# Spacing the weight loads of the key/query projection passes over a second token chunk and the next first one

## The chip, the cores and the metric

The kernel runs on all 8 cores of one Trainium2 chip, each core on its own 1024 tokens for the feed-forward part and on 1024 tokens for the attention part, with no exchange between cores inside the launch. The metric is device time in microseconds of the slowest core, as the median of the runs.

## The reference, cut to what matters

One layer: a layer norm, linear attention with random features, a gated feed-forward network with a Walsh-Hadamard transform, and a gated residual.

```python
xn = _layernorm(x)
q = (xn @ Wq.T + bq)   # 16 heads of 128;  k = (xn @ Wk.T + bk), 8 heads;  v = (xn @ Wv.T + bv)
q, k = rope(q), rope(k)
def _softmax_kernel(x, R):
    n = jnp.sqrt(jnp.sum(x * x, axis=-1, keepdims=True))
    p = jnp.einsum('...d,ed->...e', x / jnp.maximum(n, 1e-06), R)
    return jnp.concatenate([jnp.sin(p), jnp.cos(p)], axis=-1) / math.sqrt(F)
kv = einsum(kp, v); out = einsum(qp, kv)          # heads are mixed token by token
s = out @ Wo.T + bo
g = silu(fwht(silu(xn @ W1.T) * (xn @ W3.T)) @ W2.T)
return x + s * g
```

The change lies in the part that makes k, q and v; the feed-forward part behind it is not touched.

## The kernel before, in words

All five engines run one hand-written program each, held together by semaphores. The attention part is a loop over steps `gs` from 0 to 63, which every engine walks in its own order.

Steps 0 to 47 are **units** of `project` (L574 to L585): 24 heads (8 of k, 16 of q) by two chunks of 512 tokens. They go in three passes of eight heads. Pass i takes its eight heads with the first chunk (units 16i to 16i+7) and then with the second (units 16i+8 to 16i+15). Each unit is 16 matmuls of 128x512 over one head's weights, 128x2048 in bf16. The weights come from HBM in fp32 and are cast on the way, by one DMA for a head that GpSimd (POOL) issues into one of eight slots of the tile W (L483). So a head's slot is read twice, in two units that lie eight apart, and is free after the second. Steps 48 to 63 are **values** (`value`, L587 to L603): 16 matmuls each of normalised tokens against two halves of Wv. Values 0 to 7 read the loads 24 to 27 (slots 0 to 3), values 8 to 15 the loads 28 to 31 (slots 4 to 7). From step 58 the scores and from step 59 the mixing of heads (L650) run beside the values.

The other work on a unit u: ScalarE evicts it (QB, SQ) at step u+1. TensorE sums the squares (`norm2`, step u+1) and, at step u+2, rotates it by two matmuls of QC and QS, which VectorE makes at step u+1. For each group of eight units VectorE, ScalarE and VectorE again make the reciprocal norms NM (reciprocal on L1058, at step 8b+10 for group b). SyncE (SP) writes them to the small HBM tensor RD (L389) and reads each unit's row back, spread over 128 partitions, into one of three buffers BC (L393). Unit y's BC is used by `phase(y)` on VectorE at step y+13 (L1021 to L1023), **ahead of** `rope_cos` (QC) of unit y+12 in VectorE's order, so a BC that lands late holds up the work on newer units too. SP's program also loads the token tiles XT for the feed-forward part (L368, 1 MB each, six of them inside the unit loop, after the BC of y = 9, 13, ... 29) and, once the norms of the last group are there, alternates one BC with four DMAs VS<-VT that re-lay one value (`turn_value`, L379). TensorE's first mixing matmul waits for the VS of value 8.

On POOL the loop over `gs` is: the weight load of the step, then at every fourth step from 16 the reciprocal deviation RS of one token tile (L489 and L491, which wait for VectorE's statistics). `s_pj >= gs` means that unit gs-1 has been computed.

Of the kernel before, what the change touches and what calls it, by code (L numbers as in the profile page):

```python
# [28 lines left out]
NUNIT = NH * 2  # L29
NV = 16  # L30
NSTEP = NUNIT + NV
LAG = 13
NBC = 3
ATT_FILL_STEP = {3: 4, 4: 5, 6: 6, 7: 7}
NPAIR = 32
SCORE_STEP, MIX_STEP = 58, 59
# [4 lines left out]
RING = 8  # L41
# [3 lines left out]
def unit(u):  # L45

    b, x = divmod(u, 8)
    return b, x, (b // 2) * 8 + x, b % 2
# [59 lines left out]
def build_program():  # L108
# [38 lines left out]
    def sb(name, shape, dt, at=None):  # L147
        return (at or ctx).enter_context(nc.sbuf_tensor(name, shape, dt))

    def sem(name):  # L150
        return ctx.enter_context(nc.semaphore(name))
# [3 lines left out]
    d_w = [sem(f"d_w{i}") for i in range(RING)]  # L155
    d_rd, d_bc = sem("d_rd"), [sem(f"d_bc{i}") for i in range(NBC)]
    d_v = [sem(f"d_v{i}") for i in range(4)]
# [60 lines left out]
    AM = QB + SQ + QC + QS  # L218
    BC = [sb(f"BC{i}", [128, 512], F32, actx) for i in range(NBC)]
    TF = sb("TF", [128, 512], F32, actx)  # L220
# [40 lines left out]
    def slot_of(n):  # L261

        if n < N_UP:
            return n % RING
        return (n - N_UP) % 6 if n < N_W2 else (4, 5, 2, 3, 0, 1, 6, 7)[(n - N_W2) % RING]
# [3 lines left out]
    def wslot(n, lo, size):  # L269
        base = slot_of(n) * 2048 + lo  # L270
        return W[:, base:base + size]
# [17 lines left out]
    def t_made(k, g, z):  # L289
        return 8 * g + {1: 1, 2: 3, 4: 5, 3: 7}[k] + z  # L290
# [67 lines left out]
    def sync_program(sp):  # L358
# [26 lines left out]
        for y in range(NUNIT):  # L385
            b, x, n, c = unit(y)
            if x == 0:
                sp.wait_ge(s_hi, b + 1)
                sp.dma_start(RD[b, :, :], NM[0:8, :]).then_inc(d_rd, 16)  # L389
                sp.wait_ge(d_rd, 16 * b + 16)  # L390
            if y >= NBC:
                sp.wait_ge(s_r, y - NBC + 1)
            sp.dma_start(BC[y % NBC][:, :], bass.AP(RD, y * 512, [[0, 128], [1, 512]])).then_inc(d_bc[y % NBC], 16)  # L393
            if y >= 9 and (y - 9) % 4 == 0 and y < 33:
# [64 lines left out]
    def pool_program(g):  # L459
        g.dma_start(IDENT[:, :], IDENTD.ap()).then_inc(d_id, 16)  # L460

        def rotation_constants():
            for dst, src in [(COS[:, :], COSD.ap()), (SIN[:, :], SIND.ap()), (BAND[:, :], BANDD.ap()),
                             (RT[:, :], RTD.ap()), (RTS[:, :], RTSD.ap())]:
                g.dma_start(dst, src).then_inc(d_rot, 16)

        def late_constants():
            for dst, src in [(MASK[:, :], MASKD.ap()), (H128[:, :], H128D.ap()),
                             (BVB[:, :], bass.AP(BVD, 0, [[0, 128], [1, 1024]]))]:
                g.dma_start(dst, src).then_inc(d_cst, 16)  # L470

        def load(n):
            if n < N_V:
                src, j = WKQ, n
            elif n < N_WO:
                src, j = WV, n - N_V
            elif n < N_UP:
                src, j = WO, n - N_WO
            elif n < N_W2:
                src, j = W13, n - N_UP  # L480
            else:
                src, j = W2, n - N_W2
            g.dma_start(wslot(n, 0, 2048), bass.AP(src, j * 128 * 2048, [[2048, 128], [1, 2048]])  # L483
                        ).then_inc(d_w[slot_of(n)], 16)

        def rstd(tile):
            c = tile % 2
            g.wait_ge(s_st, tile + 1)
            g.tensor_tensor(RS[:, c:c + 1], MV[:, 2 * c + 1:2 * c + 2], PHASE[:, 3:4], op=ALU.add).then_inc(s_ve, 1)  # L489
            g.wait_ge(s_ve, tile + 1)  # L490
            g.tensor_tensor(RS[:, c:c + 1], RS[:, c:c + 1], PHASE[:, 2:3], op=ALU.pow).then_inc(s_rs, 1)  # L491

        g.wait_ge(d_cst32, 32)
        rstd(0)
        load(0)
        rotation_constants()
        rstd(1)
        load(1)
        rstd(2)
        load(2)  # L500
        rstd(3)
        load(3)
        load(4)
        for tile in range(4, 8):
            rstd(tile)
            if tile < 7:
                load(1 + tile)
        late_constants()
        for gs in range(NSTEP):
            if 1 <= gs <= NUNIT:  # L510
                b, x, n, c = unit(gs - 1)
                if c == 1:
                    g.wait_ge(s_pj, gs)
                    load(n + RING)
            if 16 <= gs < 48 and gs % 4 == 0:
                rstd(8 + (gs - 16) // 4)
            if gs in (56, 58, 60, 62):
                g.wait_ge(s_pj, gs)
                load(N_WO + (gs - 56) // 2)
            if gs == 50:  # L520
                g.wait_ge(s_tr, 32)
                g.dma_start(BOB[:, :], bass.AP(BOD, 0, [[0, 128], [1, DM]])).then_inc(d_bo, 16)
        g.wait_ge(s_pj, NSTEP)
        g.wait_ge(d_v[3], 64 * (NV // 4))
        for n in range(N_WO + 4, N_WO + 8):
            load(n)
        for n in range(N_WO + 8, N_UP + 6):
            g.wait_ge(s_wo, 8 * ((n - 8 - N_WO) // 4 + 1))
            load(n)
        for n in range(N_UP + 6, N_W2):  # L530
            pair, h, z = (n - 6 - N_UP) // 4, (n - 6 - N_UP) // 2 % 2, n % 2
            if h == 0:
                g.wait_ge(s_tw, t_made(4, pair, z))
                g.wait_ge(s_pr, MADE[pair, z, A12B21])
            else:
                g.wait_ge(s_pr, max(MADE[pair, z, S3T3], MADE[pair, z, S4B22]))
            load(n)
        for z in range(2):
            g.wait_ge(s_tw, t_made(4, NPR - 1, z))
            g.wait_ge(s_pr, MADE[NPR - 1, z, A12B21])  # L540
            load(N_W2 + z)
        for i in range(2):
            for z in range(2):
                g.wait_ge(s_pr, max(MADE[LATE[i], z, S3T3], MADE[LATE[i], z, S4B22]))
                load(N_W2 + 2 + 2 * i + z)
        g.wait_ge(s_pr, NPROD)
        for i in range(6, 8):
            load(N_W2 + i)
        for n in range(N_W2 + 8, N_W2 + NQUAD):
            g.wait_ge(s_wl, n - 8 - N_W2 + 1)  # L550
            load(n)


    def tensor_program(t):
        def fill(tile, half):
            f = tile * 2 + half
            if f < 16:
                bank = PT[f % 2]
                if f >= 2:
                    t.wait_ge(s_tc, f - 1)  # L560
            else:
                bank = PT[0]
                t.wait_ge(s_tc, f)
            if half == 0:
                t.wait_ge(s_xn, tile + 1)
            for i in range(8):
                k = half * 8 + i
                ins = t.transpose(bank[:, i * 128:(i + 1) * 128],
                                  XN[tile % 2][:, k * 128:(k + 1) * 128], IDENT[:, :])
            ins.then_inc(s_tr, 1)  # L570
# [88 lines left out]
        def attend_out(q, ms):  # L659

            if q == 0 and ms[0] == 0:
                t.wait_ge(s_va, NV - 1)
            if q == 1 and ms[0] == 0:
                t.wait_ge(s_va, NV)
            if q == 2 and ms[0] == 0:
                t.wait_ge(s_am, NPAIR)
            if q == 6:
                t.wait_ge(s_me, NPAIR)
            for m in ms:
                if q < 3 and (m % 2 == 0 or m == ms[0]):  # L670
                    t.wait_ge(s_me, 4 * (m // 2) + 4)
                if q == 0 and m % 4 == 0:
                    t.wait_ge(*w_landed(N_WO + m // 4))
                ins = t.matmul(P[WB[q]][:, :], MIXT[:, m * 1024 + q * 128:m * 1024 + q * 128 + 128],  # L674
                               wslot(N_WO + m // 4, (m % 4) * 512, 512), start=(m == 0), stop=(m == 15))
            if ms[-1] == 15:
                ins.then_inc(s_wo, 1)
# [5 lines left out]
        for gs in range(NSTEP + NTAIL):  # L683
# [10 lines left out]
            else:  # L694
                for i in range(4):
                    pair_work(i)
                    for q, ms in BESIDE[gs - NSTEP][i]:
                        attend_out(q, ms)
            if gs in ATT_FILL_STEP:
                fill(ATT_FILL_STEP[gs], 0)  # L700
                fill(ATT_FILL_STEP[gs], 1)
            if 0 <= gs - 1 < NUNIT:
# [135 lines left out]
    def scalar_program(a):  # L838
# [53 lines left out]
        for gs in range(NSTEP + NTAIL):  # L892
            if 0 <= gs - 1 < NUNIT:
                take(gs - 1)
            if gs - 1 in ATT_FILL_STEP:
                copy_fill(ATT_FILL_STEP[gs - 1], 0)
                copy_fill(ATT_FILL_STEP[gs - 1], 1)
            if 0 <= gs - 3 < NUNIT:
# [97 lines left out]
    def vector_program(v):  # L996
# [22 lines left out]
        def phase(y):  # L1019
            b, x, n, c = unit(y)  # L1020
            v.wait_ge(d_bc[y % NBC], 16 * (y // NBC + 1))  # L1021
            v.wait_ge(s_ue, y + 1)
# [312 lines left out]
    with nc.Block() as blk:  # L1335
        blk.sync(sync_program)
        blk.gpsimd(pool_program)
        blk.scalar(scalar_program)
        blk.vector(vector_program)
        blk.tensor(tensor_program)  # L1340
# [97 lines left out]
```

## Time and profile before

| | us |
|---|---|
| median of 3 runs | 1709.94 (1707.98 to 1997.04) |
| profiled execution | 1704.52 |
| span of its slowest core (core 0) | 1703.0 |
| spans of the eight cores | 1690.6 to 1703.0 |
| TensorE busy on core 0 | 1646.5 (97%) |
| DMA, mean busy share of the 16 engines: GpSimd's queue, SP's queue | 44.6%, 14.0% |

All rows are of core 0 unless a group says otherwise, and times within a row are counted from the span's start. A row of the timeline has the start, the length, the engine, the line, what is written and read and how many instructions are merged; the square bracket is the engine's idle time ahead of it and what ended that. SPq is SyncE's sequencer as it issues a DMA.

### The profile page before, as it was taken

To read this page: it belongs to the slowest core of one execution; us is meant where nothing else is said; L and a number is where in the kernel's file an instruction comes from. 1 tells how busy PE (TensorE), PEld (TensorE's weight loads), DVE (VectorE), ACT (ScalarE), POOL (GpSimd) and SP (SyncE) were. 2 spreads that over 40 slices of the span, in tenths; PEclk is the share of its full clock that TensorE was granted. 3 is DMA by queue.
4 is the path that set the end of the run, shared out by engine and by line. 5 is a ranking of instruction groups with operands and counts; after the bars stand their busy time and mean duration, and the time that the engine had idled before them with its cause. 6 is when DMAs were issued, how large, how long until landed. Compare 5 with 4: busy or idle time off the path is not lost.

```text
span 1703.0 us, 24160 instructions; the slowest of 8 cores (1690.6 to 1703.0 us)
## 1 busy us (share of the span) xinstructions
PE 1646.5 (97%) x7824; PEld 758.2 (45%) x7824; DVE 951.3 (56%) x1556; ACT 460.6 (27%) x755; POOL 149.5 (9%) x286
## 2 busy tenths in 40 slices
PE   4999898899999999999999999999989999999997
PEld 2444443544444444444444444444434444444443
DVE  3667877542345646656566654765485453533532
ACT  2567662400133333333333333333310000100101
POOL 2101010000000000000000000000011000000000
PEclk9999999999999999999999999999999999999999
DMA  9877788375554545455446445564499494674801
GB/s 210 181 140 168 175 161 132 62 139 102 108 98 76 87 86 85 85 111 97 78 77 128 76 85 88 85 121 75 76 203 189 87 194 74 126 147 77 189 8 62
DMA packets 77689, 193.58 MB, mean 114 GB/s; under 512 B 17616, under 2 KB 26064, under 8 KB 75520
## 3 DMA queue, kind: packets, MB, share of 16 engines
q0 software_dynamic: 36000, 127.42, 44.6%
q1 hardware_dynamic: 41568, 64.62, 14.0%
q8 instruction: 67, 1.10, 0.3%
q14 instruction: 54, 0.44, 0.1%
HBM read 300.69 MB, written 16.61 MB: 186 GB/s over the span
## 4 chain that ended last, share of the span: by engine, by line
PE 85%; DMA 7%; DVE 3%; SPq 2%; issue 2%; ACT 1%; POOL 0%; DVEq 0%; ACTq 0%; POOLq 0%
PE p L773 45%; PE p L805 25%; PE p L720 5%; PE p L582 4%; DMA BC<-RD 3%; PE p L674 2%; PE p L734 2%; SPq L379 1%; DMA W<-WKQ 1%; DMA RD<-NM 1%; PE p L598 1%; DVE NM L1058 1%; DMA QX<-XATT 1%; DMA XT<-XATT 0%; PE p L650 0%
## 5 line engine op out<-in xcount | busy, mean ns | idle before, releaser
L773 PE MATMUL p<-XNTF,W 128*128 128x512 bf16 x2040 | 465.9, 379 | 0.0
L805 PE MATMUL p<-W2T,U 128*128 128x512 bf16 x1568 | 365.3, 379 | 4.2 <-DVE W2T L1239 2.5
L773 PEld LDWEIGHTS p<-XNTF,W 128*128 128x128 bf16 x2040 | 199.5, 98 | 240.6
L805 PEld LDWEIGHTS p<-W2T,U 128*128 128x128 bf16 x1568 | 153.2, 98 | 189.9 <-issue 5.5
L773 PE MATMUL p<-XS,W 128*128 128x512 bf16 x1024 | 236.7, 379 | 0.0
L582 PE MATMUL p<-XNTA,W 128*128 128x512 bf16 x768 | 176.2, 383 | 4.5 <-ACT XNTA L847 3.5
L773 PEld LDWEIGHTS p<-XS,W 128*128 128x128 bf16 x1024 | 100.2, 98 | 120.8
L1238 DVE TENSOR_TENSOR W2T<-W2P 128x1024 bf16<-128x1024 bf16 x64 | 44.3, 692 | 193.0 <-PE p L805 191.2
L1183 DVE TENSOR_TENSOR SNX<-SNX,p 128x512 f32<-128x512 f32 x62 | 42.6, 687 | 173.4 <-PE p L773 171.9
L980 ACT ACTIVATE SIL<-p 128x512 bf16<-128x512 f32 x32 | 19.1, 597 | 425.4 <-PE p L805 409.5
L483 POOL DMA_DIRECT2D W<-W x128 | 67.6, 529 | 743.9 <-PE p L773 672.4
L805 PE MATMUL p<-W2T,UF 128*128 128x512 bf16 x480 | 129.7, 379 | 0.0
L582 PEld LDWEIGHTS p<-XNTA,W 128*128 128x128 bf16 x768 | 75.0, 99 | 94.4 <-issue 9.3
L1200 DVE TENSOR_TENSOR U<-SIL,p 128x512 bf16<-128x512 bf16 x64 | 43.9, 685 | 118.7 <-PE p L773 118.7
L1176 DVE TENSOR_TENSOR W<-W 128x1024 bf16<-128x1024 bf16 x160 | 104.1, 683 | 1.0 <-PE p L773 1.0
L912 ACT CAST U<-p 128x512 bf16<-128x512 f32 x128 | 75.0, 586 | 90.3 <-PE p L734 90.3
L1211 DVE TENSOR_TENSOR U<-U 128x1024 bf16<-128x1024 bf16 (+1 forms) x144 | 90.7, 630 | 12.7 <-ACT U L912 4.6
L925 ACT COPY p<-p 128x512 f32<-128x512 f32 x64 | 36.5, 570 | 224.1 <-PE p L773 224.1
L1212 DVE TENSOR_TENSOR U<-U 128x1024 bf16<-128x1024 bf16 (+1 forms) x144 | 89.9, 624 | 0.0
L720 PE MATMUL p<-W,MIXT 128*128 128x512 bf16 x384 | 83.0, 379 | 0.0
L805 PEld LDWEIGHTS p<-W2T,UF 128*128 128x128 bf16 x480 | 47.0, 98 | 56.6
L598 PE MATMUL p<-W,XNTA 128*128 128x512 bf16 x256 | 62.3, 391 | 4.1 <-DVE VT L1067 4.1
(104 smaller groups left out, 1527.2 us busy)
## 6 DMA issues: line engine op xcount, KB each, us to landing
W<-W POOLq DMA_DIRECT2D x128, 512.0 KB, 6.7
W<-W2Q POOLq DMA_DIRECT2D x64, 512.0 KB, 8.5
W<-WKQ POOLq DMA_DIRECT2D x24, 512.0 KB, 10.1
BC<-RD SPq DMA_DIRECT2D x48, 256.0 KB, 6.4
XT<-XFFN SPq DMA_DIRECT2D x8, 1024.0 KB, 8.6
W<-WO POOLq DMA_DIRECT2D x16, 512.0 KB, 10.6
XR<-XFFN SPq DMA_DIRECT2D x32, 256.0 KB, 22.5
OUT<-XR SPq DMA_DIRECT2D x32, 256.0 KB, 4.6
```

The costliest lines, as they stand in the source:

```text
L483: g.dma_start(wslot(n, 0, 2048), bass.AP(src, j * 128 * 2048, [[2048, 128], [1, 2048]])).then_inc(d_w[slot_of(n)], 16)
L582: ins = t.matmul(P[2 + u % 2][:, :], wslot(n, k * 128, 128), free(XNTA, c * 4 * DM + k * 128, (DM, 4), (1, 128), row=NK * TOK), start=(k = ...
L598: ins = t.matmul(P[2 + gs % 2][:, :], XNTA[:, tt * DM + k * 128:tt * DM + k * 128 + 128], wslot(n, (k % 4) * 512, 512), start=(k == 0), st ...
L720: ins = t.matmul(P[WB[r]][:, :], MIXT[:, m * 1024 + r * 128:m * 1024 + r * 128 + 128], wslot(n, (m % 4) * 512, 512), start=(m == 0), stop= ...
L773: ins = t.matmul(P[b][:, :], w, x_part(p, k), start=(k == 0 and p in (A11B11, S1T1)), stop=(k == 7), skip_group_check=True)
L805: ins = t.matmul(P[DB[tt]][:, :], rows, W2T[i % 4][:, hi * 512:hi * 512 + 512], start=(i % 16 == 0 and hi == 0), stop=(i % 16 == 15 and hi ...
L912: a.copy(u_home(2 * g + h, tc * 512, 512), P[6 + w % 2][:, :]).then_inc(s_he, 1)
L1176: v.tensor_tensor(out, one, two, op=ALU.subtract).then_inc(s_tw, 1)
L1200: v.tensor_tensor(u_home(a, tc * 512, 512), SIL[w % 2][:, :], other[:, :], op=ALU.mult).then_inc(s_gate, 1)
L1211: v.tensor_tensor(U[:, spare * TOK + lo:spare * TOK + lo + size], one, two, op=ALU.add).then_inc(s_bf, 1)
L1212: v.tensor_tensor(two, one, two, op=ALU.subtract).then_inc(s_bf, 1)
L1238: v.tensor_tensor(free(W2T[i % 4], 0, (1024, 2), (1, 512), row=2048), lo, up, op=ALU.add)
```

## The change

In pass i the load for slot x used to be issued at step 16i+9+x, one for each unit of the second chunk, as soon as its slot was free. Now a table gives the step, counted from 16i+8, for each of the eight loads: 1, 3, 4, 6, 7, 9, 10, 12 in the first two passes and 1, 3, 4, 6, 8, 10, 12, 14 in the last. So three loads of each of the first two passes move into the first chunk of the next pass (steps 17, 18, 20 and 33, 34, 36), and the last pass has loads at steps 41, 43, 44, 46, 48, 50, 52 and 54, the last four among the values. What is loaded, into which slot and in which order stays.

```diff
+PACE = ((1, 3, 4, 6, 7, 9, 10, 12), (1, 3, 4, 6, 7, 9, 10, 12), (1, 3, 4, 6, 8, 10, 12, 14))
...
         for gs in range(NSTEP):
-            if 1 <= gs <= NUNIT:
-                b, x, n, c = unit(gs - 1)
-                if c == 1:
+            for i in range(3):
+                if gs - 16 * i - 8 in PACE[i]:
                     g.wait_ge(s_pj, gs)
-                    load(n + RING)
+                    load(8 * (i + 1) + PACE[i].index(gs - 16 * i - 8))
             if 16 <= gs < 48 and gs % 4 == 0:
                 rstd(8 + (gs - 16) // 4)
```

Only POOL's order changes. These are GpSimd's instructions from the last setup DMA (BVB) to the third RS of the loop, in the kernel before; WKQ are the weights of k and q, "x8" is eight loads in a row:

```order
L470 DMA BVB<-BV 128x1024
L483 DMA W<-WKQ 128x2048 x8
L489 TENSOR_TENSOR RS<-MV,PHASEs 128x1
L491 TENSOR_TENSOR RS<-RS,PHASEs 128x1
L489 TENSOR_TENSOR RS<-MV,PHASEs 128x1
```

And the same stretch in the changed kernel, where line numbers are two higher:

```order
L472 DMA BVB<-BV 128x1024
L485 DMA W<-WKQ 128x2048 x5
L491 TENSOR_TENSOR RS<-MV,PHASEs 128x1
L493 TENSOR_TENSOR RS<-RS,PHASEs 128x1
L485 DMA W<-WKQ 128x2048 x3
L491 TENSOR_TENSOR RS<-MV,PHASEs 128x1
```

Three of the eight loads now stand behind the RS of step 16. The second place is GpSimd's way into the values (WV are the value weights, BOB a bias, WO the output weights), before:

```order
L483 DMA W<-WV 128x2048 x4
L489 TENSOR_TENSOR RS<-MV,PHASEs 128x1
L491 TENSOR_TENSOR RS<-RS,PHASEs 128x1
L483 DMA W<-WV 128x2048 x4
L522 DMA BOB<-BO 128x2048
L483 DMA W<-WO 128x2048 x16
```

and changed:

```order
L485 DMA W<-WV 128x2048 x3
L491 TENSOR_TENSOR RS<-MV,PHASEs 128x1
L493 TENSOR_TENSOR RS<-RS,PHASEs 128x1
L485 DMA W<-WV 128x2048 x3
L523 DMA BOB<-BO 128x2048
L485 DMA W<-WV 128x2048 x2
L485 DMA W<-WO 128x2048 x16
```

Two of the WV loads (steps 52 and 54) now come behind BOB, that is, while SP is issuing its VS transfers.

## Rows read from the trace of the kernel before

**Rows 1.** Windows: us, engine busy (x instructions) each, clock, DMA share, GB/s: feed-forward part.
```profile
445.40:1248.40 803.00, 801.05 (x3711) 362.81 (x3709) 475.16 (x759) 257.34 (x446) 69.61 (x132) 1.00 0.52 92
```

**Rows 2.** Windows: second chunk of pass 0, first and second of pass 1.
```profile
78.00:110.50 32.50, 32.50 (x152) 14.74 (x151) 15.35 (x30) 18.67 (x30) 3.90 (x8) 1.00 0.90 149
110.50:146.00 35.50, 34.70 (x186) 16.53 (x185) 32.96 (x61) 25.25 (x40) 1.83 (x4) 1.00 0.54 147
146.00:179.00 33.00, 33.00 (x174) 15.58 (x172) 23.29 (x41) 23.29 (x36) 5.75 (x12) 1.00 0.93 179
```

**Rows 3.** TensorE's timeline: every stall of step 16 and later in this part.
```profile
118.94 0.38 PE L612 MATMUL p<-SQ,BANDs 128*128 128x512 bf16 x1 [0.80 <-ACT SQ L858]
...
180.51 0.38 PE L619 MATMUL p<-QC,RTs 128*128 128x512 bf16 x1 [0.53 <-DVE QS L1046]
...
182.71 0.61 PE L568 MATMUL pt<-IDENTs,XN 128*128 128x128 bf16 x8 [1.61 <-ACT XNTF L847]
...
193.08 0.38 PE L612 MATMUL p<-SQ,BANDs 128*128 128x512 bf16 x1 [2.21 <-ACT SQ L858]
...
260.62 3.61 PE L598 MATMUL p<-W,XNTA 128*128 128x512 bf16 x16 [1.81 <-DVE VT L1067]
266.56 26.77 PE L598 MATMUL p<-W,XNTA 128*128 128x512 bf16 x116 [2.33 <-DVE VT L1067]
...
303.50 0.58 PE L650 MATMUL p<-QB,VS 128*128 128x256 bf16 x2 [5.84 <-DMA VS<-VT]
```

**Rows 4.** DMA BC<-RD, issue to landing: first the first chunk (115 to 147).
```profile
DMA to landing us min/median/max: 3.1/4.5/6.3
```

**Rows 5.** The same for the second chunk (147 to 180), with who waited for it.
```profile
  DVE BC L1023: 9.8, 3
...
DMA to landing us min/median/max: 7.9/9.9/16.4
```

**Rows 6.** Weight loads of WKQ issued in that second chunk: issue to landing.
```profile
DMA to landing us min/median/max: 6.8/10.8/13.2
```

**Rows 7.** Weight loads of WV (221 to 254): count, then issue to landing.
```profile
L483 POOL DMA_DIRECT2D W<-WV x8: 527/532/740, 221.2 to 249.8; - x8
...
DMA to landing us min/median/max: 8.1/9.3/11.0
```

**Rows 8.** Token tiles XT (120 to 222): count, first and last issue, issue to landing.
```profile
L368 SPq DMA_DIRECT2D XT<-XFFN x6: 384/386/663, 126.0 to 213.8; - x6
...
DMA to landing us min/median/max: 6.9/7.4/14.4
```

**Rows 9.** TensorE's timeline: units 19, 23 and 45, and value 0.
```profile
119.60 3.62 PE L582 MATMUL p<-XNTA,W 128*128 128x512 bf16 x16
...
136.90 3.62 PE L582 MATMUL p<-XNTA,W 128*128 128x512 bf16 x16
...
237.43 3.62 PE L582 MATMUL p<-XNTA,W 128*128 128x512 bf16 x16
...
250.21 3.62 PE L598 MATMUL p<-W,XNTA 128*128 128x512 bf16 x16
```

**Rows 10.** VectorE's timeline: reciprocal of the last group.
```profile
260.39 3.33 DVE L1058 RECIPROCAL NM<-NM 8x512 f32<-8x512 f32 x1
```

**Rows 11.** Core 7, the fastest: its value 0 and its reciprocal of that group.
```profile
245.42 3.62 PE L598 MATMUL p<-W,XNTA 128*128 128x512 bf16 x16
...
253.03 3.34 DVE L1058 RECIPROCAL NM<-NM 8x512 f32<-8x512 f32 x1
```

**Rows 12.** SP's timeline: VS issues of one value, without and with a weight load started.
```profile
266.41 2.60 SPq L379 DMA_DIRECT2D VS<-VT  x4
...
283.19 2.47 SPq L379 DMA_DIRECT2D VS<-VT  x4
...
286.39 5.13 SPq L379 DMA_DIRECT2D VS<-VT  x4
```

**Rows 13.** GpSimd's timeline: the load beside the last of them.
```profile
286.11 0.53 POOL L483 DMA_DIRECT2D W<-WO  x1 [30.11 <-PE p L598]
```

**Rows 14.** Core 7: the same two things, a load and the VS issues that it falls into.
```profile
277.09 0.53 POOL L483 DMA_DIRECT2D W<-WO  x1 [25.88 <-PE p L598]
...
276.19 2.42 SPq L379 DMA_DIRECT2D VS<-VT  x4
```

## The prediction, made before the changed kernel ran

> **What bounds the kernel now.** I read the page's busy shares first: TensorE is busy nearly all the time, and in the 803 us of the feed-forward part its idle time is 2.0 us [rows 1]. The change issues nothing there. So whatever it gains or loses must come from TensorE's stalls in the attention part, and it shifts the rest as a block. Next I took windows by chunk [rows 2]. The DMA engines are 0.90 and 0.93 busy in the second chunks, where one weight load is issued for each unit of a little over 4 us, and 0.54 in the first chunk between them. TensorE's timeline then gives what can be won: the stalls of 0.80, 0.53, 1.61 and 2.21 us ahead of the values, 5.15 us in all, and 1.81, 2.33 and 5.84 us among the values [rows 3]. The first four name VectorE or ScalarE as the one waited for, but those are late themselves: a BC transfer takes 4.5 us (median) to land in the first chunk and 9.9 us, at worst 16.4, in the second, where VectorE waits 9.8 us for three of them [rows 4, 5]. VectorE runs the old unit's phase ahead of the new unit's rotation, so its wait passes on to QC and QS, to the eviction, and to TensorE, two or three units later.
>
> The last part is another chain. The 5.84 us at 303.50 end with a VS transfer. SP issues these at a pace of 3.2 us a value (283.19 to 286.39: 2.5 us of VS and one BC) from the moment that the last group's norms are there: reciprocal at 260.39, first VS at 266.41 [rows 10, 12]. TensorE produces a value in some 3.5 us (16 of the 116 matmuls that took 26.77 us, a little stretched), started earlier, and is ahead by the 5.84 us [rows 3]. So the mixing starts a fixed time after that reciprocal. What the kernel gains is how much earlier the reciprocal comes, less what makes SP slower after it. The stalls of 1.81 and 2.33 us lie beside this chain and give nothing by themselves.
>
> **The change, part by part.**
>
> *Removed: three of eight loads from each second chunk.* A load occupies the engines for some 3 us: 240 loads and little else make up the 44.6% of 1703 us, 760 us / 240 = 3.2 us. Three fewer in 33 us take 0.29 off a share of 0.93, which leaves 0.64, near the first chunk's 0.54, where BC lands in 4.5 us. In the first chunk the share rises by as much, 0.54 + 9.6/35.5 = 0.81, below the 0.90 at which BC is slow. The mean over both is 0.73, so no backlog should last. I expect BC in 5 to 7 us in both, and the stalls ahead of the values gone: -5.15 us. Bounds: 0, if 0.81 delays BC as 0.93 does, and -5.15 if nothing stalls.
>
> *The reciprocal relative to value 0.* On core 0 it starts 260.39 - 250.21 = 10.2 us after value 0. On core 7 it is 253.03 - 245.42 = 7.6 us, with hardly a late BC [rows 9 to 11]. The load of step 47 is gone and that of step 48 stays, so core 0 should come near core 7: -2.6 us, bounds 0 and -2.6.
>
> *Added: two WV loads (steps 52 and 54) while SP issues VS.* The row that shows such a pair is the WO load at 286.11: the four VS issues beside it took 5.13 us where 2.47 is normal, 2.66 us more [rows 12, 13]. On core 7 the same load at 277.09 fell into VS issues of 2.42 us, no more than normal [rows 14]. So a load costs SP between 0 and 2.66 us, and two cost 0 to 5.3. I take the middle, 1.35 each: +2.7 us. SP is the bound here, so that all counts.
>
> *Weights that come later.* The eighth load of a pass is issued at step 20, after unit 19 (119.60 + 3.6 = 123.2), and unit 23 wants it at 136.90: 13.7 us [rows 9]. The slowest load of the crowded chunk took 13.2 [rows 6]. The tightest ahead of the values is load 27 of step 46: issued after unit 45 at 241.0, wanted twelve matmuls into value 0, at 250.21 + 2.6 = 252.8, so 11.8 us against at most 11.0 for WV [rows 7]. Both hold with less traffic beside them. Load 31 of step 54 has two values and twelve matmuls, 2 x 3.5 + 2.6 = 9.6 us, and a load takes 9.3 at the median and 11.0 at worst [rows 7]. It may hold TensorE 1.5 us, which the 5.84 us of waiting for VS cover; with that cover gone it would cost these 1.5 us. I take 0. The loads of steps 17 and 18 now wait for the RS of step 16 on POOL, which may cost them about a unit out of more than four. That is hidden in the same slack. The load itself takes POOL 0.53 us as before, and RS behind it waits for VectorE anyway.
>
> *The sum* against the profiled span of core 0: 1703.0 - 5.15 - 2.6 + 2.7 = 1697.95, call it -5 us. The other cores have less to lose: core 7 already spans 1690.6 us, so the slowest core should then be near 1698 us. The profiled execution was 1704.5 us, 5.4 us under the median of 1709.9, and I carry the difference over: 1709.9 - 5 = **1705 us**. For this forecast alone: all gains and no cost give -7.75 us, 1702; half the gains and the full cost give -3.9 + 5.3, 1711. Its own range is 1701 to 1709.
>
> A rule of the Trainium skill speaks against the change. The page "DMA: Bandwidth & Descriptors", section "Queues, rings and completion order", says that each DMA engine goes round-robin over the queues that have work, a packet at a time. By that rule a BC transfer on SP's queue shares with one weight load however many more wait behind it: about twice its idle 3.1 us, 6.2 us, before and after the change, and the sum would be 0. The trace shows 9.9 us at the median and 16.4 at worst [rows 5], so depth or load does matter, and the measurement decides; but the rule keeps a rival alive.
>
> **The rivals.**
>
> *The delay only moves.* A weight load took 6.8 us at least in a crowded chunk [rows 6] and the new spacing is one unit and two units in turn, 4 and 8 us, so one is still under way nearly always, now over twelve units instead of eight. If a BC is slow whenever it shares the engines with one load, each is slowed a little and the total lateness stays: 1710 us, no change. For it speaks that both queues serve the same 16 engines. Against it: BC took from 7.9 to 16.4 us with loads at 4.1 us, a spread that a single shared load does not make [rows 5].
>
> *Collisions with the token tiles, ending slower.* Six XT of 1 MB are issued between 126.0 and 213.8; they land in 7.4 us at the median and 14.4 in the worst case [rows 8]. That worst one stands just ahead of the stalls of 0.53 and 1.61 us at 180 to 183, and the next ahead of the 2.21 us [rows 3]; both were issued among weight loads. The moved loads (steps 17 to 20 and 33 to 36) fall beside two more of the six. If each collision costs about 2.2 us of TensorE whatever the spacing, four cost 8.7 instead of 5.15: 1709.9 + 3.5 = 1713 us. It decides as soon as a collision costs more than 1.3 us (5.15 / 4) with nothing gained at the reciprocal. Against it: the share of 0.81 leaves room that 0.93 does not.
>
> *SP is slowed more.* Step 50's load also reaches into the VS issues; three at 2.66 us are 8.0, against 7.75 gained: 1710 us, no change. Core 7's row speaks against it [rows 14].
>
> *Late weights.* If the pass's eighth load, next to an XT, takes 14.4 us as that XT did, each pass stalls by 1 us, and load 27 by as much: 3 us of the 5 come back, 1708 us.
>
> **How the numbers follow.** The forecast has 0.52, the delay that only moves 0.20, SP slowed more 0.08, late weights 0.08, collisions 0.12. The range goes from 1698, the best case of 1702 less 4 us for the spread of runs (two of those shown lie 2 us apart) and for what is overlooked on the gain's side, to 1712, which holds the rivals at 1708 and 1710 and leaves out most of the collisions. Within 2% (34 us, about what a measurement of this kernel can tell from no change) lie all cases: all stalls of the part together are 15 us. So 0.98 for within 2%, and 0.01 on either side.
>
> **What would show it.** In the changed profile: the DMA share of the first chunk near 0.8 and of the second near 0.65; BC landing in 5 to 7 us in both; no stall of TensorE from 118 to 193 us; the last reciprocal some 7.6 us after value 0; VS issues of more than 3 us at two values; TensorE still waiting for VS ahead of the mixing, by 4 to 7 us. A wait of the projection for W<-WKQ or W<-WV, or BC above 8 us in the first chunk, would make it wrong.

## The result and the profile after

The changed kernel takes 1702.8 us at the median of its 8 runs, against 1708.6 us at the median of 8 runs of the kernel before. The ratio of the fast runs is 0.9969, with a 95% interval of 0.9955 to 0.9983: 5.3 us (2.9 to 7.7) less. In some executions, of every kernel here, one die is granted a lower clock and the time is some per cent longer; ratios leave these out, medians hold them. The second set of runs of the same kernel, `e5_changed_again` below, gave 0.9975 (0.9966 to 0.9984). The profiled execution has core 1 as its slowest, 1700.4 us; the cores lie between 1689.7 and 1700.4.

The same windows on core 0 as in [rows 2]:

```profile
78.00:110.50 32.50, 32.50 (x152) 14.76 (x151) 17.88 (x33) 18.71 (x30) 2.21 (x5) 1.00 0.78 134
110.50:146.00 35.50, 35.50 (x190) 17.05 (x188) 31.94 (x59) 26.35 (x41) 4.31 (x10) 1.00 0.78 162
146.00:179.00 33.00, 33.00 (x179) 15.96 (x177) 27.01 (x48) 24.04 (x38) 3.48 (x6) 1.00 0.93 174
```

TensorE is busy all through these three. The DMA share has evened out between the second chunk of pass 0 and the first of pass 1, but the second chunk of pass 1 is as full as before. The landings of BC, and who waited, in the chunks of [rows 4, 5]; first the first chunk:

```profile
  DVE BC L1024: 2.7, 1
...
DMA to landing us min/median/max: 3.8/7.1/11.0
```

and the second:

```profile
  DVE BC L1024: 3.8, 3
...
DMA to landing us min/median/max: 7.9/9.0/11.7
```

The median of the second chunk fell only from 9.9 to 9.0 us; the worst fell from 16.4 to 11.7, and VectorE waits 3.8 us where it waited 9.8. The first chunk pays with 7.1 instead of 4.5 us, 11.0 at worst.

TensorE's timeline on the slowest core, core 1, from the values on, and VectorE's last reciprocal there and on core 0:

```profile
244.88 3.62 PE L599 MATMUL p<-W,XNTA 128*128 128x512 bf16 x16
...
258.58 10.52 PE L599 MATMUL p<-W,XNTA 128*128 128x512 bf16 x48 [1.65 <-DVE VT L1068]
274.17 16.23 PE L599 MATMUL p<-W,XNTA 128*128 128x512 bf16 x68 [5.07 <-DVE VT L1068]
298.52 0.58 PE L651 MATMUL p<-QB,VS 128*128 128x256 bf16 x2 [3.80 <-DMA VS<-VT]
```

```profile
252.49 3.34 DVE L1059 RECIPROCAL NM<-NM 8x512 f32<-8x512 f32 x1 [0.25 <-ACT NM L880]
```

```profile
251.20 3.34 DVE L1059 RECIPROCAL NM<-NM 8x512 f32<-8x512 f32 x1 [0.24 <-ACT NM L880]
```

Value 0 starts at 244.88 us and the reciprocal 7.6 us after it. The mixing starts 46.0 us after the reciprocal. Before the change it was 43.1 us on core 0 (303.50 - 260.39, [rows 3, 10]) and 39.9 us on this core 1. SP's and GpSimd's timelines on core 1 show where that went:

```profile
255.90 0.29 SPq L391 DMA_DIRECT2D RD<-NM  x1
262.83 0.32 SPq L395 DMA_DIRECT2D BC<-RD  x1
263.36 3.75 SPq L381 DMA_DIRECT2D VS<-VT  x4
...
271.30 3.13 SPq L381 DMA_DIRECT2D VS<-VT  x4
...
281.68 2.43 SPq L381 DMA_DIRECT2D VS<-VT  x4
```

```profile
253.59 0.53 POOL L485 DMA_DIRECT2D W<-WV  x1 [8.56 <-PE p L599]
254.11 0.54 POOL L523 DMA_DIRECT2D BOB<-BO  x1
262.74 0.53 POOL L485 DMA_DIRECT2D W<-WV  x1 [8.09 <-PE p L599]
269.64 0.53 POOL L485 DMA_DIRECT2D W<-WV  x1 [6.38 <-PE p L599]
```

In the kernel before (core 0) the small RD transfer of the last norms was answered in 2.1 us:

```profile
263.79 0.29 SPq L389 DMA_DIRECT2D RD<-NM  x1
265.89 0.32 SPq L393 DMA_DIRECT2D BC<-RD  x1
```

Now it takes 6.9 us, with the load of step 50 and BOB issued 2.3 and 1.8 us ahead of it. Everything of SP's behind it, the VS transfers too, starts that much later.

The wait ahead of the mixing has a second price. TensorE's windows of the kernel before on core 0, around the mixing at 303.50:

```profile
300.50:307.30 6.80, 3.80 (x14) 1.91 (x15) 0.82 (x2) 1.15 (x2) 0.00 (x0) 0.50 0.29 60
```

The granted clock, the third number from the end, is 0.50 there, the lower of its two levels (1.2 GHz and not 2.4). All eight cores have such a stretch, of 3.4 or 6.8 us, at this wait of 3.0 to 6.6 us, before and in the changed kernel.

One core in one execution says little here, as the cores differ by 10 us. So all runs are set side by side in stages. Each number is the median over the eight cores of the profiled execution, read from the timelines, and one execution of a kernel can differ from the next by a microsecond or two in a stage. The columns are: TensorE's idle time between 78 us and value 0; the start of value 0; from there to the last reciprocal; from the issue of the last RD to the first BC that waits for it; from the first VS issue of SP to its first of value 8; the start of the mixing.

| run | ratio to before (95%) | idle | value 0 | to reciprocal | RD | VS 0 to 8 | mixing |
|---|---|---|---|---|---|---|---|
| before | 1 | 4.20 | 249.3 | 9.0 | 2.0 | 27.2 | 299.9 |
| the change | 0.9969 (0.9955-0.9983) | 0.14 | 244.6 | 7.6 | 5.2 | 28.1 | 296.1 |
| e5_changed_again | 0.9975 (0.9966-0.9984) | 0.00 | 243.4 | 7.6 | 5.4 | 28.1 | 294.7 |
| e1_first_two | 0.9972 (0.9961-0.9983) | 0.00 | 243.7 | 9.2 | 2.2 | 27.2 | 293.8 |
| e2_last_only | 1.0016 (1.0006-1.0027) | 6.14 | 249.5 | 7.6 | 5.0 | 28.0 | 301.6 |
| e3_bob_late | 0.9973 (0.9961-0.9985) | 0.74 | 243.5 | 7.6 | 3.2 | 27.8 | 293.8 |
| e6_last_after_norms | 0.9981 (0.9972-0.9990) | 0.00 | 242.8 | 7.6 | 2.0 | 32.5 | 297.1 |
| e7_vs_split | 0.9948 (0.9934-0.9962) | 0.00 | 243.6 | 7.6 | 3.7 | 20.6 | 288.3 |
| e9_all_split | 0.9969 (0.9952-0.9985) | 0.00 | 244.4 | 7.6 | 3.6 | 21.9 | 291.0 |
| e10_before_split | 0.9973 (0.9955-0.9991) | 4.18 | 251.0 | 8.5 | 3.1 | 22.0 | 294.3 |
| e4_half_loads | none | 0.40 | 244.6 | 7.6 | 2.0 | 26.5 | 292.8 |
| e8_narrow_xt | none | 3.53 | 247.9 | 7.6 | 3.3 | 27.1 | 297.1 |

### The profile page after: what moved, and what is told of

Read it like the earlier page. It is cut to its first block, busy times and chain, and to the rows that moved or that the text cites. A ratio compares the mean times of both kernels' runs of the same rounds, so it can differ in the third digit from the quotient of the medians.

```text
span 1700.4 us, 24160 instructions; the slowest of 8 cores (1689.7 to 1700.4 us)
## 1 busy us (share of the span) xinstructions
PE 1648.8 (97%) x7824; PEld 759.4 (45%) x7824; DVE 951.2 (56%) x1556; ACT 460.9 (27%) x755; POOL 150.0 (9%) x286
## 4 chain that ended last, share of the span: by engine, by line
PE 91%; DMA 4%; DVE 2%; SPq 1%; issue 1%; ACT 0%; POOL 0%; DVEq 0%; ACTq 0%; POOLq 0%
PE p L774 45%; PE p L806 26%; PE p L583 9%; PE p L721 5%; PE p L675 2%; PE p L735 2%; PE p L599 1%; DMA W<-WKQ 1%; SPq L381 1%; DMA QX<-XATT 1%; DMA XT<-XATT 1%; PE p L613 1%; PE p L620 1%; PE p L621 1%; DMA BC<-RD 0%
```

## The experiments

**The first two passes alone.** The last pass goes back to one load per unit.

```diff
-PACE = ((1, 3, 4, 6, 7, 9, 10, 12), (1, 3, 4, 6, 7, 9, 10, 12), (1, 3, 4, 6, 8, 10, 12, 14))
+PACE = ((1, 3, 4, 6, 7, 9, 10, 12), (1, 3, 4, 6, 7, 9, 10, 12), (1, 2, 3, 4, 5, 6, 7, 8))
```

> The new spacing in passes 0 and 1 alone; the last pass issues its loads one per unit of its second chunk, as before. Theory A (BC transfers land sooner in the first two passes, and the last pass's spacing pays with a longer way from the last reciprocal to the mixing): value 0 starts as in the changed kernel (median over cores near 245 us), the reciprocal 9 us after it, the mixing 40 us after that as before and not 43; about 1702 us, the same as the changed kernel. Theory B (the gain is made at the last reciprocal, so in the last pass): 1708 us. A rival, that the delays only move to the first chunks: value 0 near 249 us and 1708 us.

Measured: 1700.7 us, ratio 0.9972, the whole gain of the change. The mixing starts 0.9 to 2.4 us earlier than in the two profiles of the changed kernel, but the times can't be told apart. Value 0 starts at 243.7 us, the reciprocal comes 9.2 us later, and the mixing 40.9 us after that, which is theory A in each stage. SP's timeline of core 0 in this run has the RD transfer answered in 2.0 us:

```profile
256.90 0.29 SPq L391 DMA_DIRECT2D RD<-NM  x1
258.91 0.32 SPq L395 DMA_DIRECT2D BC<-RD  x1
```

**The last pass alone.**

```diff
-PACE = ((1, 3, 4, 6, 7, 9, 10, 12), (1, 3, 4, 6, 7, 9, 10, 12), (1, 3, 4, 6, 8, 10, 12, 14))
+PACE = ((1, 2, 3, 4, 5, 6, 7, 8), (1, 2, 3, 4, 5, 6, 7, 8), (1, 3, 4, 6, 8, 10, 12, 14))
```

> The new spacing in the last pass alone. Theory A: value 0 starts as before (median near 249 us), the reciprocal 7.6 us after it, the mixing some 43 us after the reciprocal; together no gain, 1708 us. Theory B: most of the gain, 1703 us.

Measured: 1707.8 us against 1705.9, ratio 1.0016 (1.0006 to 1.0027), so this part of the change makes the kernel slower by itself, by 2.7 us (1.0 to 4.6). It brings the reciprocal 1.4 us nearer to value 0 and then loses 3.0 us at RD and 0.8 us at the VS issues; in this profile the idle time ahead of the values, which it does not touch in passes 0 and 1, was 1.9 us longer as well, though value 0 starts only 0.2 us later. The waits of TensorE up to 245 us on its slowest core are those of the kernel before:

```profile
PE p L613 <- ACT SQ L859: 2.2, 1, 2.2
PE p L620 <- DVE QS L1047: 2.0, 2, 1.3
PE pt L569 <- ACT XNTF L848: 1.6, 1, 1.6
```

**BOB out of the way.** In the changed kernel the bias load moves behind the last of the loop's loads.

```diff
-            if gs == 50:
+            if gs == 62:
                 g.wait_ge(s_tr, 32)
                 g.dma_start(BOB[:, :], bass.AP(BOD, 0, [[0, 128], [1, DM]])).then_inc(d_bo, 16)
```

> The changed kernel with the bias load BOB moved from step 50 to step 62, behind the norms. If the RD transfer of the last norms lands late because load 29 and BOB are ahead of it (6.9 us on core 1), RD lands in some 4 us, the mixing starts 2 to 4 us earlier, and the time is 1700 us. If the load of step 50 alone makes RD late, or SP's issues are what is slow, no change from the changed kernel, 1703 us.

Measured: RD answered in 3.2 us instead of 5.2, and the mixing at 293.8 us, 2.3 us earlier than in the first profile of the changed kernel, of which 1.1 are already there at value 0. Of the 3.2 us that RD lost, BOB beside the load accounts for 2.0, and the load of step 50 alone for 1.2. The time is 1699.7 us with a ratio of 0.9973, which can't be told from the changed kernel's: the effect is shown in the stage, not in the time.

**Half the bytes, same places.** In the kernel before, the 24 loads of the loop fetch half their columns, so the weights are partly old ones.

```diff
-            g.dma_start(wslot(n, 0, 2048), bass.AP(src, j * 128 * 2048, [[2048, 128], [1, 2048]])
+            size = 1024 if RING <= n < N_WO else 2048
+            g.dma_start(wslot(n, 0, size), bass.AP(src, j * 128 * 2048, [[2048, 128], [1, size]])
```

> The kernel before, one load per unit of each second chunk, but the 24 loads of the loop fetch only the first 1024 of 2048 columns; the other half of these weights is left as it was. If a BC is slow because more weight bytes are asked for than the engines move in a unit's time, BC lands in 5 to 6 us in the second chunks and all stalls ahead of the values go: value 0 near 244 us, about 1700 us. If sharing with one load under way is what counts, whatever the backlog, BC still takes 6 us and more and at least half of the stalls stay: 1706 us.

Measured: idle time ahead of the values 0.40 us at the median, value 0 at 244.6, mixing at 292.8, and the lowest time 1693.99 us. Its median of four executions is 1842 us, too few for a ratio; in the profiled one cores 4 and 5 were granted 0.81 of the clock, but from 306 us on, behind these stages. The weights' bytes therefore make the stalls, with every load at its old place. But BC did not land in 5 to 6 us: the means over the cores' groups of eight were 7.1 and 8.3 us in the second chunks of passes 0 and 1, against 8.4 and 10.1 before and 7.3 and 8.4 in the changed kernel. In the second chunk of pass 1 the slowest of the eight took 12.9 us (median over the cores), where it was 16.0 before and 10.0 in the changed kernel. So BC need not land in 5 to 6 us for the stalls to go.

**Token tiles.** The rival of collisions, tried in the kernel before: the six XT of the loop are cut to a quarter (the statistics then read old columns for the rest).

```diff
+            size = 512 if tile >= 10 else DM
-            sp.dma_start(XBUF[b][:, :],
-                         bass.AP(src, (tile % 8) * 128 * DM, [[DM, 128], [1, DM]])
+            sp.dma_start(XBUF[b][:, :size],
+                         bass.AP(src, (tile % 8) * 128 * DM, [[DM, 128], [1, size]])
```

> The kernel before with the six XT loads of the unit loop cut to 512 of 2048 columns (the statistics then read old columns for the rest). If the stalls ahead of the values come from collisions of XT with the weight loads, they go (0 to 1 us in place of 4.2 at the median over cores) with the weight loads as dense as before. If the dense weight loads do it alone, at least 3 us stay.

Measured: 3.5 us of idle time stay at the median; the slowest core of the profile still spans 1704.7 us. The worst core in the same window has

```profile
PE p L613 <- ACT SQ L859: 5.3, 2, 4.7
PE p L620 <- DVE QS L1047: 0.4, 1, 0.4
```

The stalls behind the late eviction are as long as ever, up to 4.7 us where 2.9 was the longest before. The one at the XNTF fill, 1.61 us in [rows 3], stood on five of the eight cores before and stands on two here. So the tiles' size has a part in where TensorE stalls, and is not the cause of the stalls. BC took only 8.2 us (mean of eight) in the second chunk of pass 1, no more than in `e4_half_loads`, where nearly all stalls went. What differs is the RD transfer ahead of it, 7.8 us here and 6.2 there; the account of the prediction comes back to it.

**The changed kernel again,** as a measure for the next two.

> The changed kernel itself, beside the next two on one chip. 0.997 of the time before; the last reciprocal 7.6 us after value 0, RD answered in some 5 us.

Measured: 1700.7 us, 0.9975. Its stages are those of the first profile within 1.5 us.

**The last pass split around the norms.** Passes 0 and 1 as changed; nothing of GpSimd's is under way when the last norms go out.

```diff
-PACE = ((1, 3, 4, 6, 7, 9, 10, 12), (1, 3, 4, 6, 7, 9, 10, 12), (1, 3, 4, 6, 8, 10, 12, 14))
+PACE = ((1, 3, 4, 6, 7, 9, 10, 12), (1, 3, 4, 6, 7, 9, 10, 12), (1, 2, 3, 4, 11, 12, 13, 14))
...
-            if gs == 50:
+            if gs == 62:
```

> Passes 0 and 1 spaced; in the last pass loads 24 to 27 one per unit (steps 41 to 44), loads 28 to 31 at steps 51 to 54, behind the RD transfer, and BOB at step 62. Theory: nothing of GpSimd's is under way when the last norms go out, so the reciprocal comes 7.6 us after value 0 and RD takes 2.0 us; four loads beside the VS issues cost SP 0.45 us each, 1.8 us, by what two cost in the changed kernel. Sum: 1.5 us better than with the first two passes alone at the reciprocal, 1.8 us worse behind it, 1700 us. Rival: loads in the values cost SP up to 2.7 us each, as one did in the kernel before, and the time is 1706 us.

Measured: 1703.4 us, 0.9981. The stages ahead came out as expected (7.6 us, RD 2.0 us), but the four loads cost SP 32.5 - 27.2 = 5.3 us, 1.3 us each and not 0.45. SP's timeline on core 0, whose loads were issued at 256.40, 261.67, 265.11 and 268.57 us, has every kind of its DMAs held:

```profile
257.36 3.48 SPq L381 DMA_DIRECT2D VS<-VT  x4
...
268.99 2.76 SPq L395 DMA_DIRECT2D BC<-RD  x1
271.85 4.69 SPq L381 DMA_DIRECT2D VS<-VT  x4
276.63 0.54 SPq L395 DMA_DIRECT2D BC<-RD  x1
277.27 2.49 SPq L381 DMA_DIRECT2D VS<-VT  x4
```

A BC that takes SP 0.54 us to issue took 2.76 us, four VS 4.69 in place of 2.49. Four loads 3 to 5 us apart cost 1.3 us each here, two some 7 us apart cost 0.45 each in the changed kernel. That closeness sets the price is not shown: a single load cost 2.66 us on core 0 of the kernel before and nothing on core 7 [rows 12, 14].

**VS transfers from two engines.** The first two passes as in `e1_first_two`, and ScalarE, which is idle for most of the values, issues half of the VS transfers.

```diff
-            for j in range(4):
+            for j in range(2):
                 sp.dma_start(bass.AP(VS, ...
...
+        def turn_rest(v):
+            hf, tt = divmod(v, 8)
...
+            a.wait_ge(s_va, v + 1)
+            for j in range(2, 4):
+                a.dma_start(bass.AP(VS, (hf * 4 + j) * 16 * 64 * 128 + tt * 8 * 128, [[64 * 128, 16], [1, 1024]]),
+                            bass.AP(VT[v % 4], j * 128, [[512, 128], [1, 128]])
+                            ).then_inc(d_v[v % 4], 16)
         for gs in range(NSTEP + NTAIL):
+            if 0 <= gs - NUNIT - 2 < NV:
+                turn_rest(gs - NUNIT - 2)
```

> The first two passes spaced, and the four VS transfers of a value issued half by SP and half by ScalarE. Theory: SP's pace of issuing is what the mixing waits for (3.2 to 3.5 us a value), so with half the issues the way from first VS to that of value 8 falls from 27 us to TensorE's own 8 x 3.5 less its lead, the mixing starts some 5 us earlier and the time is 1696 us. Rival: VS is slow in the DMA engines and not in the issuing, then the mixing starts as late as before and the time is 1701 us.

Measured: 1696.4 us, ratio 0.9948 (0.9934 to 0.9962), 9 us less than before and the best of the study. The mixing starts at 288.3 us, 5.5 us earlier than without the split. SP's timeline on its slowest core, core 0, shows that SP is no longer the bound; it waits for the values between its issues (1.84 us, from 273.81 + 1.19 to 276.84):

```profile
273.81 1.19 SPq L381 DMA_DIRECT2D VS<-VT  x2
276.84 0.33 SPq L395 DMA_DIRECT2D BC<-RD  x1
277.26 1.19 SPq L381 DMA_DIRECT2D VS<-VT  x2
280.30 0.33 SPq L395 DMA_DIRECT2D BC<-RD  x1
```

The way from SP's first VS to that of value 8 falls from 27.2 to 20.6 us, as expected: the first values are ready when SP comes to them, the later ones come at TensorE's own pace of 3.5 us. On seven of the eight cores TensorE doesn't wait at all ahead of the mixing, and no core is granted less than the full clock there. From the start of the mixing to the first matmul of the feed-forward part it takes 58.1 us, where it took 58.7 in the kernel before with such a stretch on every core. RD takes 3.7 us here and 3.1 in `e10_before_split`, against 2.2 and 2.0 without the split; ScalarE's VS transfers are under way ahead of it, and were not separated as the reason. The Trainium skill's page "DMA: Bandwidth & Descriptors", section "Issuing engines are not separate DMA queues", says that starting DMAs on several engines only saves the sequencer's time, which is usually small relative to the DMA itself. Here it saves just that, and it was the bound: the four VS and one BC of a value took SP 3.2 us.

**The same split with the last pass spaced as well** (and BOB at step 62), and **with dense loads throughout.**

> The changed kernel (all three passes spaced) with BOB at step 62 and the VS transfers split between SP and ScalarE. Theory: once SP's issuing does not bound the values, the last pass's later loads cost nothing behind the reciprocal, and RD's late landing delays only the BC of the last group; the mixing starts about 44 us after value 0, as in e7_vs_split, and the time is 1696 us, the same as e7. Rival: the loads beside the values still delay VS or BC, and TensorE waits 2 to 4 us more: 1699 us.

> The kernel before, dense loads in all passes, with nothing but the VS transfers split. If the two gains are independent (stalls ahead of value 0, and SP's pace behind it), the median core's value 0 stays near 249 us and the mixing starts some 44.5 us later, near 294: 5 to 6 us gained from 1706, 1700.5 us, and the spacing adds its 4 to 5 us to that in e7. If most of the spacing's gain was at the reciprocal, this alone comes to 1697 us, within 1 us of e7.

Measured: `e9_all_split` 0.9969 and `e10_before_split` 0.9973, on one chip. The first falls to its rival. RD takes 3.6 us, as in `e7_vs_split`, so it isn't the difference. The loads beside the values now delay the landing of VS itself, and TensorE waits for it, here on core 0 of that run:

```profile
PE p L651 <- DMA VS<-VT: 5.8, 3, 4.3
```

against 3.1 us in `e7_vs_split`; at the median over the cores it is 6.4 against 0.7 us. With the waits come stretches at a granted clock of 0.50, on all eight cores of `e9_all_split` and one of `e7_vs_split`. The mixing starts 2.6 us later, and from there to the first matmul of the feed-forward part it takes 64.7 us instead of 58.1. The second says that spacing and splitting are two gains that add: 0.0028 for the spacing of two passes, 0.0027 for the split, together 0.0055, and 0.0052 was measured for both. The three were run on three chips and each is known to 0.0011 to 0.0018, so this agrees with a sum and does not prove one. Its stages are near those expected: 4.18 us idle ahead of the values as in the kernel before, value 0 at 251.0 us where 249 was written, the mixing 43.2 us after it where 44.5 was.

## Why the prediction was right, and where it was not

The forecast of 1705 us, 5 us less, lies beside the measured 5.3 us (interval 2.9 to 7.7), and the kernel moved the way that was forecast. Two of its steps were off all the same, and that the total came so near is in part luck.

**What bounds.** TensorE's stalls in the attention part were the only place, and a fixed way from the last reciprocal to the mixing decided what they are worth. Right: the mixing starts 3.8 us earlier at the median, and the rest of the kernel follows to within 1 us.

**Removed loads.** The stalls ahead of the values went from 4.20 to 0.14 us at the median, nearly as written; three cores keep 0.3 to 2.3 us of them between 118 and 193 us. Value 0 starts 4.8 us earlier. The rest beyond the 4.1 is not idle time of this stretch. A part is the granted clock: four cores had a stretch at 0.50 between 180 and 195 us before, one has it now.

The reasons were only partly right. The share was to fall to 0.64 in the second chunk and rise to 0.81 in the first; it is 0.78 and 0.93 in the second chunks of passes 0 and 1, and 0.78 in the first. The 3.2 us for a load were right, the three fewer loads were not. In the second chunk of pass 1 (146 to 179 us, core 0) GpSimd's queue moved 3.26 MB before and 2.62 MB now, at 0.52 MB a load 6.2 and 5.0 loads, because the dense loads were still landing when the chunk was over. That took its share from 64.3% to 52.3%. SP's queue made up for it, 27.4% to 40.1% for 2.59 and 3.09 MB, a longer time for each byte.

BC was to land in 5 to 7 us in both; it takes 7.1 us at the median in the first chunk and 9.0 in the second of core 0. The prediction's own sign of being wrong, BC above 8 us in the first chunk, was there in the slowest transfers (11.0 us) and cost no stall. What vanished are the worst ones, 16.4 to 11.7 us. `e4_half_loads` shows the cause to be the bytes asked for in a unit's time.

The working also left out the RD transfer of this chunk, which all eight BC behind it wait for. It took 7.0 us at the median over the cores before, and takes 2.4 now. Added to the mean landing of the eight BC it orders the stalls better than BC does alone. Over the eight cores of all twelve profiled executions, TensorE's waits between 150 and 200 us are 0.0 us on the 32 cores where this sum is under 11 us, 0.4 at the mean on the 28 from 11 to 14.5, 2.6 on the 15 from 14.5 to 16, and 4.7 on the 21 above. No run changed RD alone, so this is a close relation and not a proof. In exchange RD rose from 2.2 to between 5.1 and 5.5 us in the first chunks of passes 1 and 2, where two loads were issued just ahead of it, and where no stall came of it.

**The reciprocal.** 7.6 us after value 0 on all cores, as written; 2.6 us of gain on core 0, as the sum had it, and 1.4 at the median. `e1_first_two` shows that it is the last pass's spacing that gives it.

**Two loads beside VS, +2.7 us.** This term was mis-sized: from 27.2 to 28.1 us, 0.9 us at the median, 0.45 for a load. And the step left something out: the RD transfer, which every VS of SP's waits for. It went from 2.0 to 5.2 us, 3.2 us on the path. The working named step 50's load as near the VS issues (a rival) and did not ask what it and BOB do to a 16 KB transfer ahead of them. The two together are 4.1 us where 2.7 were written.

**The sum.** At the median over the cores: value 0 -4.8, reciprocal -1.4, RD +3.2, VS issues +0.9, from the VS issue of value 8 to the mixing -0.7, in all -2.8 us. Medians don't add exactly: that of the mixing moved by -3.8, that of the spans by -2.8 (1698.65 to 1695.83), and by -4.0 in the second profile. The forecast of -5 us was the sum for core 0 alone, which was to come to 1698 us. Core 0 had -6.6 at value 0, -2.6 at the reciprocal, +3.6 at RD, 0.0 in the VS issues and -1.2 behind them, and spans 1695.8 us, 7.2 less. The slowest core is now core 1 with 1700.4 us, 2.6 less than the slowest before. So a larger gain and a larger cost than written, on other cores than written, came near the measured 5.3.

**Late weights, 0.** Right: no core of the changed kernel has TensorE waiting for a W load from 78 us on. In `e9_all_split` one core does, for 0.4 us.

**The wait ahead of the mixing** was to be 4 to 7 us. It is 3.6 to 6.6 us over the cores and 3.9 at the median, at the lower end. That it comes with a lower granted clock was not in the working. Not foreseen is the stall of 5.07 us at 274: VectorE can't write a fifth value before the first one's VS has landed, so TensorE, now further ahead of SP, is held there too. It is off the path, since SP decides.

**The rivals.** "The delay only moves" is refuted in passes 0 and 1: `e1_first_two` has no idle time left at the median, and 2.9 us on its worst core. The round-robin rule that the prediction takes from the Trainium skill (page "DMA: Bandwidth & Descriptors", section "Queues, rings and completion order") would have made the sum 0 as applied there; the first chunk's BC, 5.8 us at the median over cores now, is near its 6.2, the dense chunk's 10.1 before is not. "Collisions" is refuted by `e8_narrow_xt`, and by the changed kernel, where they became more and the stalls went. "SP is slowed more" is what the last pass does, through RD more than through the issues: alone it costs 2.7 us.

What stays open is why BC takes 7 to 8 us even with half the bytes; three of them are issued at once at the head of a group and share the queue, which was not tried apart. Nor was it tried to keep the loads away from the RD transfers alone, the last one or that of each chunk.

## What to carry to other kernels

Spacing loads pays where short transfers with a deadline run beside them, and there the busy share of the DMA engines was no guide: it stayed at 0.93 in the chunk whose stalls went. The stalls followed the whole way of the short transfers, the RD round trip and the BC behind it. Before a load is moved later, look for the one small transfer that a whole queue waits for: here a 16 KB round trip lost 3.2 us to a load and a bias that could have come later. Where a queue that issues is the bound, a second idle engine that issues half is worth as much as the whole spacing.

## What the runs showed of the hardware

- A DMA that GpSimd starts can make SP's own issues longer: four issues took mostly 2.42 to 2.60 us undisturbed, 4.69 us with four loads in 12 us, 5.13 us beside one load on core 0 and no more than usual beside one on core 7; one BC issue took 2.76 us instead of 0.54.
- A 16 KB write to HBM and its answer took 2.0 us with no load just issued, 3.2 us with one and 5.2 us with one and a 512 KB broadcast, at the median over eight cores; behind two loads in the first chunks it took 5.1 to 5.5 us where 2.2 was usual.
- Halving the bytes of each weight load changed the landing of a 256 KB transfer beside it only from 8.4 to 7.1 us and from 10.1 to 8.3 us (mean of eight, median over cores).
- The granted clock fell to 0.50 (1.2 GHz) for 3.4 or 6.8 us at TensorE's wait of 3.0 to 6.5 us ahead of the mixing, on all eight cores of the kernel before; in `e7_vs_split`, without that wait on seven of eight, no core has it there.
